# Splitting the row maxima after the transpose, on VectorE, instead of before it, on GpSimd

## The chip, the cores and the metric

The kernel runs on one core of a Trainium2 chip. The metric is the device time of one execution in microseconds (us), the median of three. The engines are called as in the profile: PE is TensorE, DVE is VectorE, ACT is ScalarE, POOL is GpSimd, SP is SyncE.

## The reference

A transformer block on x of shape (4, 1024, 256): `x + attention(xn) + experts(xn)` with `xn = layernorm(x)`. The part that the change touches is the attention, 16 heads of width 16:

```
scores = einsum('bhqd,bhkd->bhqk', q, k)
scores = where(causal, scores, -1e30) + alibi_bias
w = softmax(scores / sqrt(D))
ctx = einsum('bhqk,bhkd->bqhd', w, v)
```

The experts part routes each of 4096 tokens to 2 of 8 experts and adds their weighted outputs.

## The kernel before

The program has four stages: `project` (layernorm, q, k, v, router logits), `attend`, `experts`, `combine`. Only `attend` is touched. It works through 16 "quads" (a batch and 4 of the 16 heads), numbered t = 0 to 15. Each quad needs two passes over its scores.

The first pass finds each query's row maximum. Its work is cut into 18 items, k = 0 to 17, called (j, k) below, where j is how far the item's quad is ahead of the one in the loop. Every item holds 1024 columns of scores. PE computes them into one of two slots of `mpsum` (L890), and DVE takes the maximum along each row into `maxima` (L689: one custom instruction and a short accumulator read for each query tile, one or two in an item). The semaphore `m_ready` tells DVE that an item is there; `m_taken` tells PE that DVE has finished, so that PE can't start item n + 2 before DVE is through with item n.

Item k = 18 turns the maxima. `maxima` holds 128 queries by 32 (4 heads x 8 tiles) in f32. POOL negates them and splits them into three bf16 parts whose sum is the negated maximum, in five small instructions, each waiting for the one before (`split_maxima`, L643 to L657). PE multiplies all 96 columns with a bf16 identity (L878), which puts them, turned, into a buffer of the score ring. ACT copies them to `mparts` in SBUF (`turned`, L830). A DMA on the SP queue then writes them as three extra rows of `qs` (L600, `maxima_rows`), so that the second pass gets scores with the maximum already subtracted.

The second pass runs over 9 units for each quad, 4 heads each: PE computes 512 columns of scores into one of three buffers of `spsum` (L916), ACT takes the exponential into `probs` (L838), POOL masks the diagonal tiles (L666), and PE multiplies with the values (L936, the products of a unit are issued behind the scores of the unit after it). A user of the score ring waits for the release of the one three places before it (`score_buffer`, order in `SCORE_SEQ`).

The order on PE is written out by hand: the loop over a quad has 18 pairs, p = 0 to 17, two pairs to a unit. In pair p PE issues a head's scores, then the items of `PAIR_ITEMS[p]`, then the other head's scores, then products. `PAIR_ITEMS` is one item in each pair: (1, 8) to (1, 17) in pairs 0 to 9, (2, 0) to (2, 7) in pairs 10 to 17; item (1, 18) is put in front of (2, 2) in pair 12. DVE works through the same list, without k = 18. Behind every second item DVE does one step of the routing, which gives out work in the loops t = 0 to 5: one or two small instructions, each followed by a wait for its own semaphore. From t = 5 on POOL also issues indirect DMAs (L640).

Ahead of the loop stand the items (0, 0) to (0, 17) and (1, 0) to (1, 7), here numbered by quad; item (0, 18) comes behind (1, 1).

Of the kernel before, what the change touches and what calls it, by code (L numbers as in the profile page):

```python
# [108 lines left out]
def pair_items():  # L109

    first = NI - 1 - LEAD
    out = [[(1, LEAD + p)] for p in range(first)] + [[(2, k)] for k in range(LEAD)]
    out[first + 2].insert(0, (1, NI - 1))
    return out


# [11 lines left out]
def item_orders():  # L130


    seq = [(0, k) for k in range(NI - 1)] + [(1, 0), (1, 1), (0, NI - 1)] + [(1, k) for k in range(2, LEAD)]
    for t in range(B * NQ):
        for p, pair in enumerate(PAIR_ITEMS):
            seq += [COUNTS] * ((t, p) == COUNT_AT) + [(t + j, k) for j, k in pair if t + j < B * NQ]
    return {item: n for n, item in enumerate(item for item in seq if item[1] != NI - 1)}
# [17 lines left out]


SCORE_SEQ, SCORE_AT = score_slots()
T_UNIT, T_HEAD = next((n, h) for (_, n, h), after in zip(SCORE_SEQ[1:], SCORE_SEQ[2:]) if after == ("T", 1))


def head_buffers(nc, ctx):
# [357 lines left out]
def attend(nc, ins, scratch, keep, heads):  # L519
# [3 lines left out]
    with ExitStack() as ctx:  # L523
# [3 lines left out]
        probs = sb("probs", [P, PRING, 4, CH])  # L527
        junk = sb("junk", [P, 2, S], BF16)
        maxima = sb("maxima", [P, 2, 4, KT])
        mrest = sb("mrest", [P, 4 * KT])  # L530
        msplit = sb("msplit", [P, 3, 4 * KT], BF16)
        mparts = sb("mparts", [12 * KT, 2, P], BF16)
        ident_b = sb("ident_b", [P, P], BF16)
        room, early = keep["w_gu_room"], keep["route"]
        rank_of, tile_no, reset, ones, tri = (early[name] for name in ("rank_of", "tile_no", "reset", "ones", "tri"))
        logit, escale = keep["logits"][:, :, :], keep["escale"]
# [23 lines left out]
        t_taken = sem("t_taken")  # L560
        max_step = sem("max_step")
        max_split = sem("max_split")
        ident_set = sem("ident_set")
        s_ready = sem("s_ready")
        exp_done = sem("exp_done")
        masked = sem("masked")
# [13 lines left out]
        def wait_apart(eng, sem, value):  # L580


            eng.wait_ge(sem, value)
            eng.sem_inc(passed, 1)
# [11 lines left out]
        @block.sync  # L596
        def _(sp):
            def maxima_rows(n, hq):
                sp.wait_ge(t_taken, n + 1)
                sp.dma_start(qs[hq][R_MAX:ROWS, :, :], mparts[:, hq % 2, :]).then_inc(mrow_in[hq], 16)  # L600

            load_quad(sp, scratch, heads, 0, 1)
            maxima_rows(0, 0)
            load_quad(sp, scratch, heads, 0, 2)

            def body(t, b, hq, has):
                if has(3):
                    sp.wait_ge(pv_done, PRING + NU * t)
                    load_quad(sp, scratch, heads, *quad(b, hq, 3))
                if has(1):  # L610
                    maxima_rows(t + 1, (hq + 1) % NQ)
                if t == MAP_FROM:
                    sp.wait_ge(routed, 1)
                if MAP_FROM <= t < MAP_FROM + NE:
                    e = t - MAP_FROM
                    sp.dma_start(keep["w_gu"][:, e * DH:(e + 1) * DH], ins["w_gu"][:, e * DH:(e + 1) * DH]).then_inc(keep["w_gu_in"], 16)

            steps(sp, body)
            sp.wait_ge(entries_out, 16 * 2 * NT)
            sp.dma_start(keep["places"][:, :, :].rearrange("p s c -> p (s c)"), scratch["map"].rearrange("(p s) c -> p (s c)", p=P)).then_inc(keep["places_in"], 16)  # L620

        @block.gpsimd
        def _(pool):
            def body(t, b, hq, has):
                for j in range(1, NU + 1):
                    if j == NU and not has(1):
                        continue
                    mask_unit(NU * t + j, j % NU)
                    if j == T_UNIT - 1 and has(1):
                        split_maxima(t + 1)  # L630
                    if j in MAP_UNITS and t >= MAP_FROM:
                        map_entries(NU * t + j, len(MAP_UNITS) * (t - MAP_FROM) + MAP_UNITS.index(j))

            def map_entries(n, part):

                wait_apart(pool, exp_done, 4 * n + SRING)
                wait_apart(pool, routed, 1)
                for e in range(2 * part, min(2 * part + 2, 2 * NT)):
                    k, i = e % 2, e // 2
                    pool.indirect_dma_start(scratch["map"], bass.IndirectOffsetOnAxis(ap=keep["slot"][:, k, i:i + 1].bitcast(U32), axis=0),  # L640
                                            keep["entries"][:, k, i, :], None).then_inc(entries_out, 16)

            def split_maxima(t):  # L643

                top = maxima[:, t % 2].rearrange("p h q -> p (h q)")
                wait_apart(pool, m_taken, ITEM_NO[t, NI - 2] + 1 + RING)
                if t > 0:
                    pool.wait_ge(t_ready, t)
                pool.tensor_scalar(msplit[:, 0], top, -1.0, None, ALU.mult).then_inc(max_step, 1)  # L649
                pool.wait_ge(max_step, 4 * t + 1)  # L650
                pool.tensor_tensor(mrest[:, :], top, msplit[:, 0], ALU.add).then_inc(max_step, 1)
                pool.wait_ge(max_step, 4 * t + 2)
                pool.tensor_scalar(msplit[:, 1], mrest[:, :], -1.0, None, ALU.mult).then_inc(max_step, 1)
                pool.wait_ge(max_step, 4 * t + 3)
                pool.tensor_tensor(mrest[:, :], mrest[:, :], msplit[:, 1], ALU.add).then_inc(max_step, 1)
                pool.wait_ge(max_step, 4 * t + 4)
                pool.tensor_scalar(msplit[:, 2], mrest[:, :], -1.0, None, ALU.mult).then_inc(max_split, 1)  # L657

            def mask_unit(n, u):

                if not DIAG[u]:
                    return
                wait_apart(pool, exp_done, 4 * n + 4 + SRING)
                for c in DIAG[u]:
                    part = probs[:, u % PRING, :, c:c + P]
                    pool.affine_select(out=part, in_=part, compare_op=ALU.is_ge, fill=0.0, base=0,  # L666
                                       pattern=[[0, 4], [1, P]], channel_multiplier=-1).then_inc(masked, 1)

            pool.tensor_scalar(ident_b[:, :], keep["ident"][:, :], 1.0, None, ALU.mult).then_inc(ident_set, 1)
            split_maxima(0)  # L670
            mask_unit(0, 0)
            steps(pool, body)

        @block.vector
        def _(dve):
# [2 lines left out]

            def item(t, hq, k):

                n = ITEM_NO[t, k]
                slot = n % RING
                dve.wait_ge(m_taken, n + 1)
                if k == 0 and t >= 2:
                    dve.wait_ge(max_split, t - 1)
                wait_apart(dve, m_ready, n + 1)
                for h, qt, c in ITEMS[k]:
                    w = (qt + 1) * P
                    last = dve.tensor_tensor_reduce(junk[:, slot, c:c + w], mpsum[:, slot, c:c + w], keep["mask"][:, S - w:S], 1.0, 3 * NEG,  # L689
                                                    ALU.add, ALU.max, maxima[:, hq % 2, h, qt:qt + 1])  # L690
                last.then_inc(m_taken, 1)

            def routing():

# [111 lines left out]
            route = routing()  # L806
            for k in range(NI - 1):
                item(0, 0, k)
            for k in range(LEAD):
                item(1, 1, k)  # L810

            def body(t, b, hq, has):
                for p in range(PAIRS):
                    if (t, p) == COUNT_AT:
                        count_item()
                    for j, k in PAIR_ITEMS[p]:
                        if has(j) and k < NI - 1:
                            item(t + j, (hq + j) % NQ, k)
                    if p % 2 == 1:
                        next(route, None)  # L820
# [4 lines left out]
        def _(act):  # L825
            act.sem_inc(exp_done, SRING)

            def turned(t):
                act.wait_ge(t_ready, t + 1)
                act.activation(mparts[:, t % 2, :], spsum[0:12 * KT, SCORE_AT["T", t] % SRING, 0:P], ACT.Copy).then_inc(t_taken, 1)  # L830

            def exp(n, u, h):

                m = 4 * n + h
# [2 lines left out]
                    act.wait_ge(pv_done, n + 1)  # L837
                act.activation(probs[:, u % PRING, h], spsum[:, SCORE_AT["S", n, h] % SRING], ACT.Exp, scale=SCALE).then_inc(exp_done, 1)  # L838

            turned(0)  # L840
            for h in range(4):
                exp(0, 0, h)
            exp(1, 1, 0)
# [1 line left out]
            def body(t, b, hq, has):  # L845
                for j in range(1, NU + 1):
# [4 lines left out]
                    if j < NU or has(1):  # L851
                        for h in range(1 if j == 1 else 0, 4):
                            exp(n, u, h)
                            if (j, h) == (T_UNIT, T_HEAD) and has(1):
                                turned(t + 1)
                            if (j, h) == (3, 2):
                                act.wait_ge(low_done, t + 1)
                                act.activation(keep["ctxT"][:, ds(t, 1), 0:CH].rearrange("p a c -> p (a c)"), cpsum[:, :], ACT.Copy).then_inc(ctx_taken, 1)
# [8 lines left out]
        def _(pe):  # L867
            pe.sem_inc(pv_done, PRING)
            pe.sem_inc(ctx_taken, 1)
            pe.wait_ge(cleared, 1)  # L870
            pe.wait_ge(ident_set, 1)
            pe.wait_ge(const_in, 16 * 2 * NQ)

            def item(t, b, hq, k):
                if k == NI - 1:
                    score_buffer("T", t)
                    pe.wait_ge(max_split, t + 1)
                    pe.matmul(spsum[0:12 * KT, SCORE_AT["T", t] % SRING, 0:P], msplit[:, :, :].rearrange("p j m -> p (j m)"), ident_b[:, :],  # L878
                              start=True, stop=True).then_inc(t_ready, 1)
                    return  # L880
                n = ITEM_NO[t, k]
                slot = n % RING
# [62 lines left out]
                item(0, 0, 0, k)  # L945

            for k in range(LEAD):
                if k == 2:
                    item(0, 0, 0, NI - 1)
                item(1, 0, 1, k)  # L950
                if k == LEAD - 4:
# [452 lines left out]
```

## Time and profile before

| | |
|---|---|
| median of 3 runs | 864.38 us (864.07 to 864.82) |
| profiled execution | 864.07 us |
| its span, first to last instruction | 862.3 us |
| busy: PE / DVE / ACT / POOL | 93% / 65% / 56% / 51% of the span |
| mean granted TensorE clock | 0.958 of full speed |
| turned maxima 0 to 15 (L878) | at 138.8 to 539.8 us of the span |

The span is what the trace covers; 1.8 us of the profiled execution lie around it. PE's busy share is modelled from pipelined matmuls, so it says that PE had instructions under way, not that it ran at its peak.

### The profile page before, as it was taken

How to read it: one execution, taken by the hardware profiler on the slowest of the kernel's cores; microseconds unless marked ns; L12 is line 12 of the kernel's file. 1: busy time of each engine (PE TensorE's matmuls, PEld its weight loads, DVE VectorE, ACT ScalarE, POOL GpSimd, SP SyncE). 2: the span in 40 equal slices, each digit the busy share in tenths (PEclk: the TensorE clock that was granted, in tenths of full speed). 3: DMA queues.
4: the chain of work that ended last, by engine and by line, in shares of the span. 5: the costliest groups of instructions: out<-in, count | busy, mean ns of one | idle time of the engine just before them, and what ended most of it. 6: DMA issues, size and time to landing. Idle time of an engine off the chain costs nothing. (4 is left out here: it accounts for less than half of the span.)

```text
span 862.3 us, 18143 instructions
## 1 busy us (share of the span) xinstructions
PE 798.6 (93%) x6338; PEld 490.5 (57%) x6338; DVE 564.3 (65%) x1496; ACT 483.0 (56%) x1027; POOL 437.4 (51%) x559
## 2 busy tenths in 40 slices
PE   4999968999999999999999999838999999998697
PEld 2555512444443344444444444317999999997697
DVE  4767579999999988888888888002434343432377
ACT  1444402777777777777777778833333333333474
POOL 6666501222212166444565432233777777775497
PEclk9999955999999999999999999978999999999699
DMA  8899784976447755687755600029222222222595
GB/s 195 279 275 288 252 131 60 116 87 75 58 54 82 87 88 85 84 112 87 100 90 87 91 3 2 6 86 300 92 92 93 92 94 92 94 95 69 155 262 172
DMA packets 93649, 100.51 MB, mean 117 GB/s; under 512 B 32700, under 2 KB 74300, under 8 KB 93500
## 3 DMA queue, kind: packets, MB, share of 16 engines
q1 hardware_dynamic: 84600, 80.40, 47.4%
q0 software_dynamic: 8960, 18.95, 7.1%
q8 instruction: 52, 0.85, 0.5%
q14 instruction: 37, 0.30, 0.1%
HBM read 63.89 MB, written 35.00 MB: 115 GB/s over the span
## 5 line engine op out<-in xcount | busy, mean ns | idle before, releaser
L689 DVE CUSTOM_DVE_ANT_0 junk<-mpsum,mask 128x128 bf16<-128x128 f32 (+7 forms) x512 | 358.9, 754 | 46.6 <-issue 32.4
L838 ACT ACTIVATE probs<-spsum 128x512 f32<-128x512 f32 x576 | 315.1, 603 | 99.6 <-PE spsum L916 93.7
L916 PE MATMUL spsum<-qs,ks 105*128 105x512 bf16 (+3 forms) x768 | 200.5, 330 | 4.9 <-ACT probs L838 3.4
L890 PE MATMUL mpsum<-ks,qs 102*128 102x512 bf16 (+3 forms) x768 | 184.0, 344 | 15.3 <-DVE maxima L689 8.8
L936 PE MATMUL cpsum<-probs,vs 128*17 128x256 f32 (+2 forms) x2560 | 154.1, 361 | 2.0 <-POOL probs L666 1.7
L1109 PEld LDWEIGHTS gu<-xTs,w_now 128*128 128x128 f32 x1152 | 141.1, 193 | 4.4 <-issue 0.8
L1109 PE MATMUL gu<-xTs,w_now 128*128 128x128 f32 x1152 | 141.7, 277 | 0.3 <-issue 0.3
L666 POOL TENSOR_SCALAR_AFFINE_SELECT probs<-probs 128x512 f32<-128x512 f32 x128 | 79.1, 637 | 108.6 <-ACT probs L838 108.1
L890 PEld LDWEIGHTS mpsum<-ks,qs 102*128 102x128 bf16 x768 | 68.3, 100 | 95.1 <-DVE maxima L689 34.9
L916 PEld LDWEIGHTS spsum<-qs,ks 105*128 105x128 bf16 x768 | 67.0, 97 | 95.3 <-ACT probs L838 43.3
L936 PEld LDWEIGHTS cpsum<-probs,vs 128*17 128x17 f32 x2560 | 59.0, 96 | 83.2 <-issue 30.2
L1087 DVE TENSOR_TENSOR hT<-gu,gate 128x256 f32<-128x256 f32 x72 | 30.5, 424 | 109.2 <-ACT gate L1058 109.2
L1024 POOL DMA_INDIRECT rows<-xn_rows,places x72 | 82.8, 1150 | 27.9 <-issue 15.9
L1029 POOL DMA_INDIRECT expert_rows<-y,places x72 | 75.1, 1044 | 41.1 <-ACT y L1063 28.0
L1080 DVE COPY w_now<-w_gu 128x1024 f32 x72 | 50.1, 696 | 65.5 <-issue 65.5
L649 POOL TENSOR_SCALAR msplit<-maxima 128x32 bf16<-128x32 f32 x16 | 4.6, 289 | 160.9 <-DVE maxima L689 160.9
L1058 ACT ACTIVATE gate<-gu 128x256 f32<-128x256 f32 x72 | 27.6, 383 | 101.4 <-PE gu L1109 101.4
L1118 PE MATMUL yp<-w_down,hT 128*128 x288 | 74.2, 380 | 0.2 <-DVE hT L1087 0.2
L640 POOL DMA_INDIRECT slot_map<-entries,slot x64 | 62.5, 977 | 18.4 <-issue 14.2
L505 PE MATMUL qkpsum<-ctxT 128*128 128x512 f32 x128 | 60.3, 619 | 1.0 <-DVE ctxT L433 1.0
L1118 PEld LDWEIGHTS yp<-w_down,hT 128*128 128x128 f32 x288 | 49.1, 190 | 4.3 <-issue 0.6
L1063 ACT ACTIVATE y<-yp 128x256 f32<-128x256 f32 x72 | 27.6, 383 | 31.4 <-PE yp L1118 31.4
(122 smaller groups left out, 700.1 us busy)
## 6 DMA issues: line engine op xcount, KB each, us to landing
qk_parts<-ctxT SPq DMA_DIRECT2D x32, 384.0 KB, 3.8
qs<-qk_parts SPq DMA_DIRECT2D x96, 128.0 KB
ks<-qk_parts SPq DMA_DIRECT2D x96, 128.0 KB
yk<-expert_rows SPq DMA_DIRECT2D x32, 256.0 KB, 3.1
v_rows<-ctxT SPq DMA_DIRECT2D x8, 544.0 KB, 3.6
vs<-v_rows SPq DMA_DIRECT2D x16, 272.0 KB, 10.9
ctxT<-in_x SPq DMA_DIRECT2D x8, 512.0 KB, 6.2
xn_rows<-ctxT SPq DMA_DIRECT2D x8, 512.0 KB, 5.7
```

Source lines behind the costliest of these rows:

```text
L505: last = pe.matmul(qkpsum[:, q % 2], w_qk[:, dh, q], xT[:, par, dh], start=dh == 0, stop=dh == DH - 1)
L640: pool.indirect_dma_start(scratch["map"], bass.IndirectOffsetOnAxis(ap=keep["slot"][:, k, i:i + 1].bitcast(U32), axis=0), keep["entries"][ ...
L666: pool.affine_select(out=part, in_=part, compare_op=ALU.is_ge, fill=0.0, base=0, pattern=[[0, 4], [1, P]], channel_multiplier=-1).then_inc ...
L689: last = dve.tensor_tensor_reduce(junk[:, slot, c:c + w], mpsum[:, slot, c:c + w], keep["mask"][:, S - w:S], 1.0, 3 * NEG, ALU.add, ALU.ma ...
L838: act.activation(probs[:, u % PRING, h], spsum[:, SCORE_AT["S", n, h] % SRING], ACT.Exp, scale=SCALE).then_inc(exp_done, 1)
L890: last = pe.matmul(mpsum[:, slot, at + c:at + e], qs[hq][0:R_MAX, h, qt * P:(qt + 1) * P], ks[hq][0:R_MAX, h, c:e], start=True, stop=True)
L916: last = pe.matmul(spsum[:, SCORE_AT["S", n, h] % SRING, c:c + w], ks[hq][:, h, kt * P:(kt + 1) * P], qs[hq][:, h, q0:q0 + w], start=True, ...
L936: last = pe.matmul(cpsum[32 * h:32 * h + VW, q0 % CH:q0 % CH + w], vs[hq][:, kt, h], probs[:, u % PRING, h, c:c + w], start=i == 0 and (u, ...
L1024: pool.indirect_dma_start(rows[:, s % RR], None, scratch["xn"], bass.IndirectOffsetOnAxis(ap=places[:, s, 0:1].bitcast(U32), axis=0)).then ...
L1029: pool.indirect_dma_start(scratch["y"], bass.IndirectOffsetOnAxis(ap=places[:, s, 1:2].bitcast(U32), axis=0), y[:, s % RR], None).then_inc ...
L1109: last = pe.matmul(gu[:, s % 2, P * c:P * (c + 1)], w_now[:, s % 2, dh, P * c:P * (c + 1)], xT[:, s % 2, dh], start=dh == 0, stop=dh == DH ...
L1118: last = pe.matmul(yp[:, s % 2, 0:D], hT[:, s % 2, dh], w_down[:, ds(e * DH + dh, 1)].rearrange("p a c -> p (a c)"), start=dh == 0, stop=d ...
```

## The change

Item 18 keeps its place in the list of steps but its work moves. PE transposes the f32 maxima as they are (128 x 32 in, 32 x 128 out, with the f32 identity). DVE then makes the three bf16 parts from the transposed block in PSUM, in four instructions on 32 partitions x 128 columns, each behind a wait for the one before, and writes them straight to `mparts`; then it releases the DMA. POOL's five instructions, the bf16 identity and ACT's copy go. Item 18 is one pair earlier: in front of (2, 1) in pair 11 and, before the loop, in front of (1, 1). DVE now has it in its own list, so it stands between (2, 0) and (2, 1) there too.

```diff
-    out[first + 2].insert(0, (1, NI - 1))
+    out[first + 1].insert(0, (1, NI - 1))
...
-    seq = [(0, k) for k in range(NI - 1)] + [(1, 0), (1, 1), (0, NI - 1)] + [(1, k) for k in range(2, LEAD)]
+    seq = [(0, k) for k in range(NI - 1)] + [(1, 0), (0, NI - 1)] + [(1, k) for k in range(1, LEAD)]
...
             def maxima_rows(n, hq):
-                sp.wait_ge(t_taken, n + 1)
+                sp.wait_ge(max_split, n + 1)
                 sp.dma_start(qs[hq][R_MAX:ROWS, :, :], mparts[:, hq % 2, :]).then_inc(mrow_in[hq], 16)
...
-            def split_maxima(t):
-                top = maxima[:, t % 2].rearrange("p h q -> p (h q)")
-                wait_apart(pool, m_taken, ITEM_NO[t, NI - 2] + 1 + RING)
-                if t > 0:
-                    pool.wait_ge(t_ready, t)
-                pool.tensor_scalar(msplit[:, 0], top, -1.0, None, ALU.mult).then_inc(max_step, 1)
...
-                pool.tensor_scalar(msplit[:, 2], mrest[:, :], -1.0, None, ALU.mult).then_inc(max_split, 1)
...
             def item(t, hq, k):      # DVE
...
-                if k == 0 and t >= 2:
-                    dve.wait_ge(max_split, t - 1)
...
+                dve.wait_ge(t_ready, t + 1)
+                mT = spsum[0:4 * KT, SCORE_AT["T", t] % SRING, 0:P]
+                first, second, third = (mparts[4 * KT * j:4 * KT * (j + 1), hq % 2] for j in range(3))
+                rest = mrest[4 * KT:8 * KT, :]
+                dve.tensor_scalar(first, mT, -1.0, None, ALU.mult).then_inc(max_step, 1)
+                dve.wait_ge(max_step, 3 * t + 1)
+                dve.scalar_tensor_tensor(rest, mT, -1.0, first, ALU.mult, ALU.subtract).then_inc(t_taken, 1)
+                dve.wait_ge(t_taken, t + 1)
+                dve.tensor_copy(second, rest).then_inc(max_step, 1)
+                dve.wait_ge(max_step, 3 * t + 2)
+                dve.tensor_tensor(third, rest, second, ALU.subtract).then_inc(max_step, 1)
+                dve.wait_ge(max_step, 3 * t + 3)
+                dve.sem_inc(max_split, 1)
...
-            def turned(t):           # ACT
-                act.wait_ge(t_ready, t + 1)
-                act.activation(mparts[:, t % 2, :], spsum[0:12 * KT, SCORE_AT["T", t] % SRING, 0:P], ACT.Copy).then_inc(t_taken, 1)
...
             def item(t, b, hq, k):   # PE
                 if k == NI - 1:
                     score_buffer("T", t)
-                    pe.wait_ge(max_split, t + 1)
-                    pe.matmul(spsum[0:12 * KT, SCORE_AT["T", t] % SRING, 0:P], msplit[:, :, :].rearrange("p j m -> p (j m)"), ident_b[:, :],
-                              start=True, stop=True).then_inc(t_ready, 1)
+                    pe.wait_ge(m_taken, ITEM_NO[t, NI - 2] + 1 + RING)
+                    pe.transpose(spsum[0:4 * KT, SCORE_AT["T", t] % SRING, 0:P], maxima[:, hq % 2].rearrange("p h q -> p (h q)"), keep["ident"][:, :]).then_inc(t_ready, 1)
                     return
```

## Rows read from the trace of the kernel before

"Turned maxima n" is item 18 of quad n; items are called (j, k) as above. In the timeline a bracket gives the engine's idle time before the row and what ended it.

**Rows 1.** The page, part 1: busy time and share of the span.

```profile
PE 798.6 (93%) x6338; PEld 490.5 (57%) x6338; DVE 564.3 (65%) x1496; ACT 483.0 (56%) x1027; POOL 437.4 (51%) x559
```

**Rows 2.** Busy time in two stretches (columns: engine, us, instructions).

```profile
214.00:241.70 27.70, 27.14 (x273) 11.74 (x265) 25.69 (x80) 20.80 (x40) 6.29 (x13) 1.00 0.59 72
...
378.60:404.80 26.20, 26.05 (x259) 11.66 (x257) 22.45 (x65) 20.45 (x41) 14.09 (x21) 1.00 0.66 92
```

**Rows 3.** The waits from 150 to 300: total, times, longest.

```profile
PEld mpsum L890 <- DVE maxima L689: 17.7, 34, 1.3
```

**Rows 4.** The waits from 330 to 535: total, times, longest.

```profile
DVE junk L689 <- issue: 25.7, 63, 0.8
```

**Rows 5.** The timeline at turned maxima 7 and 14: start, duration, engine, line.

```profile
330.40 0.22 PE L878 MATMUL spsum<-ident_b,msplit 128*96 128x128 bf16 x1
...
514.04 0.22 PE L878 MATMUL spsum<-ident_b,msplit 128*96 128x128 bf16 x1
```

**Rows 6.** The timeline: weight loads that open three units around turned maxima 10.

```profile
406.04 0.10 PEld L916 LDWEIGHTS spsum<-qs,ks 105*128 105x128 bf16 x1 [0.42 <-ACT probs L838]
...
408.87 0.10 PEld L916 LDWEIGHTS spsum<-qs,ks 105*128 105x128 bf16 x1 [0.42 <-ACT probs L838]
...
411.92 0.11 PEld L916 LDWEIGHTS spsum<-qs,ks 105*128 105x128 bf16 x2 [0.42 <-ACT probs L838]
```

**Rows 7.** The timeline of DVE there: item (2,0) ends, item (2,1).

```profile
408.31 0.08 DVE L689 DVE_READ_ACCUMULATOR2_ANT maxima<- 128x1 f32 x1
408.31 1.08 DVE L689 CUSTOM_DVE_ANT_0 junk<-mpsum,mask 128x896 bf16<-128x896 f32 x1
...
409.53 0.08 DVE L689 DVE_READ_ACCUMULATOR2_ANT maxima<- 128x1 f32 x1
```

**Rows 8.** The timeline there: PE's weight load for item (2,3).

```profile
409.96 0.53 PEld L890 LDWEIGHTS mpsum<-ks,qs 102*128 102x128 bf16 x3
```

**Rows 9.** The timeline: an item's last DVE instruction and the PE load behind it.

```profile
163.11 0.08 DVE L689 DVE_READ_ACCUMULATOR2_ANT maxima<- 128x1 f32 x1
...
163.25 0.33 PEld L890 LDWEIGHTS mpsum<-ks,qs 102*128 102x128 bf16 x3 [0.39 <-DVE maxima L689]
```

**Rows 10.** The timeline of DVE: two chained small operations and the next item.

```profile
212.42 0.19 DVE L740 TENSOR_TENSOR w_gu<-w_gu 128x32 f32<-128x32 f32 x1
212.64 0.18 DVE L741 TENSOR_SCALAR w_gu<-w_gu 128x32 f32<-128x32 f32 x1
213.04 1.09 DVE L689 CUSTOM_DVE_ANT_0 junk<-mpsum,mask 128x896 bf16<-128x896 f32 x1 [0.22 <-DVE w_gu L741]
```

**Rows 11.** Groups by line and shape, 150 to 360: busy, mean ns.

```profile
L689 DVE CUSTOM_DVE_ANT_0 junk<-mpsum,mask 128x128 bf16<-128x128 f32 x31 | 8.8, 285 | 0.0
...
L736 DVE TENSOR_TENSOR w_gu<-w_gu 128x256 f32<-128x256 f32 x2 | 1.1, 572 | 0.0
...
L717 DVE TENSOR_TENSOR w_gu<-w_gu 128x256 f32<-128x256 f32 x2 | 0.8, 422 | 0.0
...
L762 DVE TENSOR_SCALAR w_gu<-w_gu 128x8 f32<-128x8 f32 x1 | 0.2, 167 | 0.0
```

**Rows 12.** The same view of the whole span, the cast of 512 columns.

```profile
L448 DVE CAST ctxT<-ctxT 128x512 bf16<-128x512 f32 x32 | 14.2, 444 | 1.1
```

**Rows 13.** The timeline at turned maxima 6: DVE's last read, PE's load for (2,3).

```profile
304.17 0.08 DVE L689 DVE_READ_ACCUMULATOR2_ANT maxima<- 128x1 f32 x1
...
304.74 0.53 PEld L890 LDWEIGHTS mpsum<-ks,qs 102*128 102x128 bf16 x3
```

**Rows 14.** The timeline of DVE in the prologue: items (1,0), (1,1), (1,2).

```profile
138.13 0.08 DVE L689 DVE_READ_ACCUMULATOR2_ANT maxima<- 128x1 f32 x1
...
139.37 0.08 DVE L689 DVE_READ_ACCUMULATOR2_ANT maxima<- 128x1 f32 x1
140.19 0.96 DVE L689 CUSTOM_DVE_ANT_0 junk<-mpsum,mask 128x768 bf16<-128x768 f32 x1 [0.74 <-issue]
```

**Rows 15.** Groups by line and shape, whole span: a transpose of f32 on PE.

```profile
L1222 PE MATMUL backT<-ident,ctxn 128*128 128x128 f32 x64 | 10.6, 293 | 2.7 <-DVE ctxn L1281 2.7
```

More of the change, by code:

```diff
@@ L157 @@
 SCORE_SEQ, SCORE_AT = score_slots()
-T_UNIT, T_HEAD = next((n, h) for (_, n, h), after in zip(SCORE_SEQ[1:], SCORE_SEQ[2:]) if after == ("T", 1))
 def head_buffers(nc, ctx):
@@ L529, in attend @@
         maxima = sb("maxima", [P, 2, 4, KT])
-        mrest = sb("mrest", [P, 4 * KT])
-        msplit = sb("msplit", [P, 3, 4 * KT], BF16)
+        mrest = sb("mrest", [8 * KT, P])
         mparts = sb("mparts", [12 * KT, 2, P], BF16)
-        ident_b = sb("ident_b", [P, P], BF16)
         room, early = keep["w_gu_room"], keep["route"]
@@ L562, in attend @@
         max_split = sem("max_split")
-        ident_set = sem("ident_set")
         s_ready = sem("s_ready")
@@ L628, in body @@
                     mask_unit(NU * t + j, j % NU)
-                    if j == T_UNIT - 1 and has(1):
-                        split_maxima(t + 1)
                     if j in MAP_UNITS and t >= MAP_FROM:
@@ L641, in map_entries @@
                                             keep["entries"][:, k, i, :], None).then_inc(entries_out, 16)
-            def split_maxima(t):
-                top = maxima[:, t % 2].rearrange("p h q -> p (h q)")
-                wait_apart(pool, m_taken, ITEM_NO[t, NI - 2] + 1 + RING)
-                if t > 0:
-                    pool.wait_ge(t_ready, t)
-                pool.tensor_scalar(msplit[:, 0], top, -1.0, None, ALU.mult).then_inc(max_step, 1)
[L650 to L656, printed above, removed]
-                pool.tensor_scalar(msplit[:, 2], mrest[:, :], -1.0, None, ALU.mult).then_inc(max_split, 1)
             def mask_unit(n, u):
@@ L667, in mask_unit @@
                                        pattern=[[0, 4], [1, P]], channel_multiplier=-1).then_inc(masked, 1)
-            pool.tensor_scalar(ident_b[:, :], keep["ident"][:, :], 1.0, None, ALU.mult).then_inc(ident_set, 1)
-            split_maxima(0)
             mask_unit(0, 0)
@@ L679, in item @@
             def item(t, hq, k):
-                n = ITEM_NO[t, k]
-                slot = n % RING
-                dve.wait_ge(m_taken, n + 1)
-                if k == 0 and t >= 2:
-                    dve.wait_ge(max_split, t - 1)
[L686 to L691, printed above, removed]
+                if k < NI - 1:
+                    n = ITEM_NO[t, k]
+                    slot = n % RING
+                    dve.wait_ge(m_taken, n + 1)
+                    wait_apart(dve, m_ready, n + 1)
+                    for h, qt, c in ITEMS[k]:
+                        w = (qt + 1) * P
+                        last = dve.tensor_tensor_reduce(junk[:, slot, c:c + w], mpsum[:, slot, c:c + w], keep["mask"][:, S - w:S], 1.0, 3 * NEG,
+                                                        ALU.add, ALU.max, maxima[:, hq % 2, h, qt:qt + 1])
+                    last.then_inc(m_taken, 1)
+                    return
+                dve.wait_ge(t_ready, t + 1)
[11 more added lines that the diff above has]
+                dve.sem_inc(max_split, 1)
             def routing():
@@ L808, in _ @@
                 item(0, 0, k)
-            for k in range(LEAD):
+            item(1, 1, 0)
+            item(0, 0, NI - 1)
+            for k in range(1, LEAD):
                 item(1, 1, k)
@@ L816, in body @@
                     for j, k in PAIR_ITEMS[p]:
-                        if has(j) and k < NI - 1:
+                        if has(j):
                             item(t + j, (hq + j) % NQ, k)
@@ L838, in exp @@
                 act.activation(probs[:, u % PRING, h], spsum[:, SCORE_AT["S", n, h] % SRING], ACT.Exp, scale=SCALE).then_inc(exp_done, 1)
-            turned(0)
             for h in range(4):
@@ L853, in body @@
                             exp(n, u, h)
-                            if (j, h) == (T_UNIT, T_HEAD) and has(1):
-                                turned(t + 1)
                             if (j, h) == (3, 2):
@@ L870, in _ @@
             pe.wait_ge(cleared, 1)
-            pe.wait_ge(ident_set, 1)
             pe.wait_ge(const_in, 16 * 2 * NQ)
@@ L947, in _ @@
             for k in range(LEAD):
-                if k == 2:
+                if k == 1:
                     item(0, 0, 0, NI - 1)
```

## The prediction

> **What bounds the kernel now.** I read the page's busy shares first, then stretches of the attention, then the waits there, then single instructions around one turned block of maxima. The shares say little: PE is at 93%, DVE at 65% of the span [rows 1]. By stretches the attention falls in two. While the routing steps run, DVE is busy for 25.69 of 27.70 us [rows 2], and most of the rest is the 0.22 us behind each routing step before the next item may start [rows 10]: some nine such gaps in a quad's 18 pairs are 2.0 us, so DVE has nothing to spare. PE waits for it there: 17.7 us in 34 waits [rows 3]. That holds for the loops t = 0 to 5. From there on a quad takes 26.23 us (turned maxima 7 to 14, (514.04 - 330.40) / 7 [rows 5]). DVE is busy for 22.45 of 26.20 us [rows 2] and starved: 25.7 us in 63 waits in which no release is shown, over some 7.8 quads, so 3.3 us in each [rows 4]. PE has instructions under way for 26.05 of 26.20 us; ACT is busy for 20.45 [rows 2]. So DVE sets the pace first, then PE, at a granted clock of 1.00 in both.
>
> **What leaves, and what it gave.** POOL's split runs beside all this; POOL is busy for 6.29 and 14.09 us of the two stretches [rows 2], and nobody but the turn waits for it. Taking it away gives nothing by itself. PE's matmul in bf16 is in a unit of 3.05 us (408.87 to 411.92), the unit before took 2.83 (406.04 to 408.87) [rows 6]: item 18 costs PE's queue 0.22 us. ACT's copy (part of the same 0.22) leaves an engine with idle time.
>
> **What DVE gets.** Four instructions of 128 columns, on 32 partitions. No row shows just these; the nearest are: the maximum over 128 columns from PSUM, 285 ns; 8 columns, 167 ns; 256 columns from SBUF, 422 ns [rows 11]; a cast of 512 columns, 444 ns [rows 12]. Between 8 and 256 columns the straight line gives 167 + 255 x 120 / 248 = 290 ns, which agrees with the 285. I take 0.285 for each of the three arithmetic ones. For the copy to bf16 I take the line from 167 (8 columns) to 444 (512): 0.235. Sum 1.09 us. Between chained instructions the waits cost little: one starts 0.22 after another that lasts 0.19 [rows 10], so 0.03 for each of three gaps. Behind the last there is 0.22 before the next item [rows 10]. In all 1.09 + 0.09 + 0.22 = 1.40 us for each block.
>
> The ends for this: four instructions at the 8-column price give 4 x 0.167 + 0.09 + 0.22 = 0.98. If each chained wait cost the full 0.22 it would be 1.40 + 3 x 0.19 = 1.97. Should the three with SBUF inputs also run as slowly as L736 beside L717 (572 against 422 ns for one shape [rows 11]), 0.45 more: 2.42. I stay by 1.40, since its rows are the nearest in length and in form.
>
> The Trainium skill, VectorE: DVE Perf Modes, section Rules for kernel authors, says of chained DVE operations that their count matters and not their semaphores, since the pipeline drains behind each anyhow. By that rule alone the block would cost its four durations, 1.09 us, and the whole change some 4.6 us less than I forecast below. The trace agrees between chained operations, within 0.03 us, but shows 0.22 us before the next item, whose waits are for other engines' semaphores too [rows 10]; I go by the row.
>
> **Who is behind it.** DVE's list has (2,0), block, (2,1). Behind the block wait (2,1) and all later items; PE may not start item (2,3) before (2,1) is taken, and behind (2,3) in PE's queue stand the last scores of that unit, the products, and everything else. The block is ready in time: PE's transpose needs only that (1,17) is taken, the release that PE's load for (2,1) waits for anyway (163.25 at block 1 [rows 9]), and PE then has the time of (2,0) on DVE to do it in: 1024 columns, more than the 1.08 us of 896 columns [rows 7]. On PE it is now an f32 transpose, recorded in two parts, 293 ns each for the similar L1222 [rows 15]; I put 0.2 to 0.5 us on it. It lies in the unit ahead of (2,3), hence under the wait computed next, and not beside it.
>
> Where PE sets the pace (blocks 7 to 14, eight of them, all alike by the constant 26.23 us): (2,0) ends on DVE at 408.31 to 408.39 and (2,1) follows at once, until 409.61 [rows 7]. PE loads for (2,3) at 409.96 [rows 8]. The load follows the release by 0.06 us where it waits for it (163.19 to 163.25 [rows 9]). Now (2,1) would end at 409.61 + 1.40 = 411.01, the load come at 411.07: 1.11 us later than it does. The slack that hides DVE work today is 409.96 - 409.61 - 0.06 = 0.29 us, no more. The items behind find DVE catching up from its 3.3 us, so one stall of 1.11 a block: 8 x 1.11 = 8.88 us. PE's own saving of 0.22 in the later unit is inside this figure, since the load's time is set by DVE alone.
>
> Block 6 comes just after the routing's end: (2,1) ends at 304.25, the load is at 304.74 [rows 13]; 304.25 + 1.40 + 0.06 - 304.74 = 0.97 us.
>
> Blocks 1 to 5 are where DVE has no idle time at all: each costs its full 1.40, 7.00 us. PE's wait for POOL's split disappears there, but it isn't what is late; DVE is.
>
> Block 0, ahead of the loop: (1,0) ends at 138.13, then comes the block, 139.53; (1,1) takes 139.45 - 138.14 = 1.31, so (1,2) starts at 140.84, not 140.19, since PE's wait for the split holds it back today (0.74 us idle) [rows 14]. 0.65 us, if none is caught up behind it. The DMA of the rows leaves about when it does now.
>
> Block 15 has no items behind it (no quad 16), and DVE is free: 0.
>
> Moving item 18 a pair earlier costs nothing apart from the place on DVE: as shown, its only release is one that the item behind it needs too. The SP queue's DMA leaves no later in any block after 0 relative to what needs it, and three pairs lie between.
>
> **Sum.** 8.88 + 0.97 + 7.00 + 0.65 + 0 = 17.50 us. The profiled execution took 864.07 us (span 862.3 and 1.8 around it); with the change 881.6. The median of the runs is 0.31 above it: 881.9.
>
> **Rivals.**
> The same mechanism but dearer (A2): each chained wait on DVE costs 0.22, so a block 1.97. Fifteen blocks (0 to 14) feel the 0.57: 8.6 more, 890.5. For it: an item that follows a routing step does pay 0.22. Against: the chained rows.
> Hidden where PE is the bound (B): the stall at (2,3) is made good again within the quad, since the first load of each unit is released by ACT today (0.42 us idle [rows 6]) and so some of PE's time is latency, not work. Then blocks 6 to 14 cost nothing and 7.65 remain: 872.0. Against: each later instruction of PE keeps its place behind (2,3), and 26.05 of 26.20 us have work under way.
> Not slower (C): DVE's chain falls into its own idle time, and the queue of PE is 0.22 shorter for blocks 1 to 15, -3.3: 861.1. The place is the gap before PE's load of (2,3), the point from which it decides is 0.29 us of added DVE time. For it: 3.3 us of idle DVE in a late quad. Against: in blocks 1 to 5 there is no idle time to fall into, and even the low end, 0.98, is over three times the slack.
>
> **Chances.** Forecast 0.62, A2 0.13, B 0.13, C 0.12. The time is that of the forecast, 881.9. The range leaves out C and what lies beyond A2: from B, 872.0, to A2, 890.5. From no change this kernel's measurement can tell about 0.2%, 1.7 us. Faster has two thirds of C, 0.08; within 0.2% the rest of it, where only part of the 3.3 us comes, 0.04; slower 0.88.
>
> **What would show it.** In the changed kernel's profile: four new instructions of DVE, 0.24 to 0.29 us each, with gaps near 0.03 (else A2, or the low end); from the end of (2,0) to the start of (2,1) 1.40 us; PE's load for (2,3) with an idle time of about a microsecond released by the maxima line in the late quads (none: B or C); the quads' period 26.23 + 1.1 = 27.3 us late and 1.4 us longer while the routing runs; DVE's idle of 3.3 us a late quad still largely there. I am wrong if the late period stays at 26.2, or if DVE had time in the early loops that the gaps of 0.22 hide.

## The result, and the profile after

The changed kernel takes 880.73 us (median, 879.84 to 881.36), the one before 864.60 beside it: a ratio of 1.0176 with a 95% interval of 1.0163 to 1.0191. It is slower by 16.1 us; forecast were 17.5 (881.9, range 872.0 to 890.5). The changed kernel's profiled execution took 878.63 us with a span of 876.8, so its trace shows 14.5 us of difference. The stages behind the attention, which the change doesn't touch, happened to be 1.5 us shorter there, taken together; the attention accounts for 16.0, as the table below shows.

The page, part 1, of the changed kernel, to be read against [rows 1]:

```profile
PE 801.6 (91%) x6338; PEld 489.4 (56%) x6338; DVE 580.4 (66%) x1560; ACT 484.0 (55%) x1011; POOL 407.5 (46%) x478
```

POOL has lost 30 us of busy time, DVE gained 16, and the span grew by 14.5: the work moved to the busier engine of the two. The busy time in two stretches of the changed kernel (columns as in [rows 2]; the second is one quad, the first is as long as in [rows 2], while a quad there now takes 28.6 to 29.4 us):

```profile
214.00:241.70 27.70, 26.00 (x252) 11.17 (x254) 25.48 (x77) 20.32 (x38) 4.92 (x8) 1.00 0.54 65
393.00:420.10 27.10, 26.25 (x263) 11.59 (x257) 23.46 (x68) 20.53 (x39) 12.65 (x17) 1.00 0.65 91
```

In the first, PE's busy time fell from 27.14 to 26.00 us of 27.70, while DVE's stayed near 25.5: DVE sets the pace there and PE waits more. In the second DVE's rose from 22.45 to 23.46 of a quad which is now 27.1 us long. DVE in the late quads still has 3.6 us of 27.1 without work, so the block isn't too much for DVE. That it stands in the wrong place is what e3 will show.

Around block 10, the timeline of the changed kernel. The rows answer [rows 7]: PE's transpose is done, (2,0) ends on DVE, then come the block and (2,1).

```profile
418.75 0.27 PE L861 MATMUL spsum<-ident,maxima 128*32 128x128 f32 x1
...
419.81 0.08 DVE L664 DVE_READ_ACCUMULATOR2_ANT maxima<- 128x1 f32 x1
419.81 0.27 DVE L672 TENSOR_SCALAR mparts<-spsum 32x128 bf16<-32x128 f32 x1
420.12 0.28 DVE L674 SCALAR_TENSOR_TENSOR mrest<-spsum,mparts 32x128 f32<-32x128 f32 x1
420.43 0.22 DVE L676 CAST mparts<-mrest 32x128 bf16<-32x128 f32 x1
420.68 0.28 DVE L678 TENSOR_TENSOR mparts<-mrest,mparts 32x128 bf16<-32x128 f32 x1
421.29 1.09 DVE L664 CUSTOM_DVE_ANT_0 junk<-mpsum,mask 128x896 bf16<-128x896 f32 x1 [0.33 <-DVE mparts L678]
...
422.52 0.08 DVE L664 DVE_READ_ACCUMULATOR2_ANT maxima<- 128x1 f32 x1
```

From the end of (2,0) to the start of (2,1) it is 421.29 - 419.81 = 1.48 us, which was 0 before. The four instructions start 0.31, 0.31 and 0.25 apart, gaps of 0.03 to 0.04, and 0.33 follow the last. The transpose ended at 419.02, 0.79 before DVE came to it, so it held nothing up. PE's load for item (2,3), the answer to [rows 8], is now behind a wait:

```profile
422.65 0.33 PEld L872 LDWEIGHTS mpsum<-ks,qs 102*128 102x128 bf16 x3 [1.19 <-DVE maxima L664]
422.66 0.61 PE L872 MATMUL mpsum<-ks,qs 102*128 102x512 bf16 x3 [0.70 <-DVE maxima L664]
```

The waits of the changed kernel from 345 to 550 us (total, times, longest) have a row that the kernel before had none of in [rows 4]'s stretch:

```profile
PEld mpsum L872 <- DVE maxima L664: 8.3, 7, 1.2
```

It is this one wait, once a quad. Early, block 1, where DVE never idles:

```profile
166.10 0.27 DVE L672 TENSOR_SCALAR mparts<-spsum 32x128 bf16<-32x128 f32 x1
...
167.59 1.09 DVE L664 CUSTOM_DVE_ANT_0 junk<-mpsum,mask 128x896 bf16<-128x896 f32 x1 [0.33 <-DVE mparts L678]
```

1.49 us again, and nothing to absorb it.

**By quads.** ACT copies the low half of each quad's context once (L858 before). The start of that copy in a trace, minus its start in the kernel before, is how late the kernel has become by the middle of the quad; its growth from quad to quad is the price of one block. All in us:

| price of | forecast | changed kernel | e1 | e2 | e3 | e5 | e6 | e7 | e8 | e9 | e10 | e11 |
|---|---|---|---|---|---|---|---|---|---|---|---|---|
| blocks 1 to 5, mean | 1.40 | 1.41 | 0.13 | 0.60 | 1.23 | 0.17 | 1.52 | 1.87 | 1.41 | 0.13 | 0.00 | 0.15 |
| block 6 | 0.97 | 0.73 | 1.90 | -0.19 | 0.02 | 2.29 | 0.82 | 0.91 | 0.75 | -0.48 | -0.46 | -0.47 |
| a late block, median of 7 to 13 | 1.11 | 0.87 | 2.01 | 0.12 | 0.32 | 1.91 | 1.10 | 1.19 | 1.00 | 1.13 | -0.16 | -0.16 |

For the changed kernel the start of quad 0 adds 1.20 (0.53 of it are there before block 0: its DVE finished item (0,17) at 137.40, the kernel before at 136.87), block 14 adds 0.88 and block 15 -0.02: 1.20 + 7.07 + 0.73 + 6.98 - 0.02 = 15.96 us. e4 is told by itself. The means over blocks 1 to 5 hide unlike blocks in e1, e2, e7 and e11, which is told with these runs.

### The profile page after: what moved, and what is told of

Its sections match the earlier page's. It is cut to its first block and busy times, and to the rows that moved or that the text cites. A ratio compares the mean times of both kernels' runs of the same rounds, so it can differ in the third digit from the quotient of the medians.

```text
span 876.8 us, 18100 instructions
## 1 busy us (share of the span) xinstructions
PE 801.6 (91%) x6338; PEld 489.4 (56%) x6338; DVE 580.4 (66%) x1560; ACT 484.0 (55%) x1011; POOL 407.5 (46%) x478
## 5 line engine op out<-in xcount | busy, mean ns | idle before, releaser
L898 PE MATMUL spsum<-qs,ks 105*128 105x512 bf16 (+3 forms) x768 | 198.4, 330 | 4.8 <-ACT probs L825 3.4
L1011 POOL DMA_INDIRECT expert_rows<-y,places x72 | 81.1, 1127 | 48.7 <-ACT y L1045 48.7
L1006 POOL DMA_INDIRECT rows<-xn_rows,places x72 | 69.7, 968 | 27.9 <-PE tp L1079 18.0
L380 POOL TENSOR_TENSOR ctxT<-ctxT 128x512 bf16<-128x512 f32 x32 | 34.9, 1090 | 20.4 <-DVE ctxT L447 19.9
```

The costliest lines, as they stand in the source:

```text
L898: last = pe.matmul(spsum[:, SCORE_AT["S", n, h] % SRING, c:c + w], ks[hq][:, h, kt * P:(kt + 1) * P], qs[hq][:, h, q0:q0 + w], start=True, ...
L1006: pool.indirect_dma_start(rows[:, s % RR], None, scratch["xn"], bass.IndirectOffsetOnAxis(ap=places[:, s, 0:1].bitcast(U32), axis=0)).then ...
L1011: pool.indirect_dma_start(scratch["y"], bass.IndirectOffsetOnAxis(ap=places[:, s, 1:2].bitcast(U32), axis=0), y[:, s % RR], None).then_inc ...
```

## The experiments

Theory: a block costs what it takes out of DVE's list just ahead of an item that PE will need, beyond PE's slack there. Rivals: PE's f32 transpose, its earlier place, or the hand-over between engines costs the time, whoever splits.

**e1. The split off DVE.** The f32 transpose and pair 11 stay.

```diff
+            def turned(t):      # ACT
+                act.activation(mneg[:, t % 2, :], spsum[0:4 * KT, ...], ACT.Copy, scale=-1.0).then_inc(t_taken, 1)
...
+            def split_maxima(t):      # POOL, 32 x 128, four instructions
+                pool.wait_ge(t_taken, t + 1)
+                if issued[0]:
+                    pool.wait_ge(entries_out, 16 * issued[0])
```

> The changed kernel with its f32 transpose and its place in pair 11, but the split off VectorE: ACT copies the transposed block, negated, to SBUF and POOL makes the three parts there, 32 partitions x 128 columns. Theory (the time is the 1.48 us that the block takes out of DVE's list between (2,0) and (2,1)): near the kernel before, 863.5 to 866. Rival (PE's f32 transpose or its earlier place costs the time): it stays near the changed kernel, 875 or more. In the late quads the theory expects the period 26.2 us again, the rival 27.1.

Measured: 881.76 us (1.0201 of the kernel before, 1.0181 to 1.0221). By the whole time the rival has won; the quads say otherwise. Blocks 1 to 5 fall from 1.41 to 0.13 on average (block 1 still costs 0.50, block 2 gives 0.26 back, the others cost 0.00 to 0.22), and it is only from block 6 on, where POOL has its indirect DMAs as well, that 1.9 to 2.0 us a quad are lost. A timeline of a late quad of e1 shows to whom:

```profile
417.10 0.53 POOL L651 TENSOR_SCALAR mparts<-mneg 32x128 bf16<-32x128 f32 x1 [10.67 <-ACT mneg L836]
...
420.16 1.04 POOL L641 DMA_INDIRECT slot_map<-entries,slot  x1 [0.92 <-ACT probs L844]
...
423.21 0.13 PEld L940 LDWEIGHTS cpsum<-probs,vs 128*17 128x17 f32 x8 [0.65 <-POOL probs L667]
...
426.84 0.35 PEld L940 LDWEIGHTS cpsum<-probs,vs 128*17 128x17 f32 x16 [1.31 <-POOL probs L667]
```

POOL's split starts behind the turn, its indirect DMAs behind that, and the masks behind those: PE's products wait 0.65 and 1.31 us for POOL. One stall has been taken away and another put in its place, so this run could not tell the theories apart in the late quads.

**e2. One instruction in place of four.**

```diff
-                dve.tensor_scalar(first, mT, -1.0, None, ALU.mult).then_inc(max_step, 1)
...
+                dve.tensor_scalar(first, mT, -1.0, None, ALU.mult).then_inc(t_taken, 1)
                 dve.wait_ge(t_taken, t + 1)
...
-                dve.tensor_tensor(third, rest, second, ALU.subtract).then_inc(max_step, 1)
```

> The changed kernel with only the first of the four VectorE instructions; the second and third part of the maxima stay zero, set once. The block then takes 0.27 + 0.33 = 0.60 us of DVE. Theory: late quads hide up to 1.48 - 0.87 = 0.61 us, so nothing remains of 0.87 there; blocks 1 to 5 pay 0.60 each, 3.0; ahead of the loop 1.20 - 0.88 = 0.3. In all 864.6 + 3.3 = 867.9. Rival (a constant price of the turn, whatever stands behind it on DVE): at least 0.5 a block stays everywhere, 872 or more.

Measured: 868.25 us (1.0048; 1.0031 to 1.0065). As the theory had it, 867.9: 0.60 early and 0.12 late. The transpose, its place and the hand-over are all in this kernel, and a late quad pays 0.12. By the slack of 0.51 and the 0.11 of the removed wait (both worked out below) a block of 0.60 should be free there, so at most some 0.14 are left for these three. (The early blocks aren't alike: block 2 costs 0.16, block 3 1.00, the others 0.60 to 0.62.)

**e3. Pair 12**, in the loop only: `out[first + 2].insert(0, (1, NI - 1))`.

> The changed kernel with item 18 back in front of (2, 2) in pair 12, in the loop only. Theory: the early quads pay the same (DVE has no idle time wherever it stands); in the late quads DVE idles 0.3 us before (2, 2), but then the release of (2, 3) to PE comes late instead of (2, 1): 413.75 against 413.02, so about 0.75 a block in place of 0.87. 9 x 0.12 less than the changed kernel: 879.6. Rival (the move a pair earlier is what costs): at least half comes back, below 873.

Measured: 873.70 us (1.0103; 1.0086 to 1.0120), neither the theory's 879.6 nor below the rival's 873. Half the loss is gone for one pair. The timeline of DVE around the block in a late quad of e3:

```profile
416.76 0.28 DVE L672 TENSOR_SCALAR mparts<-spsum 32x128 bf16<-32x128 f32 x1
...
417.63 0.28 DVE L678 TENSOR_TENSOR mparts<-mrest,mparts 32x128 bf16<-32x128 f32 x1
...
418.24 0.96 DVE L664 CUSTOM_DVE_ANT_0 junk<-mpsum,mask 128x768 bf16<-128x768 f32 x1 [0.33 <-PE mpsum L872]
```

The block lies where DVE would have stood idle for (2,2). I had allowed 0.3 us for that, but worked the rest out from PE's slack as I had for the forecast, which is too small by 0.22 (below). That explains half of the 0.43 by which the expected 0.75 a late block missed; the other half is open. Early, a block costs 1.3 for 1.5: it follows a routing step there (0.03 us between them), whose own 0.22 us of waiting ahead of the next item is then, as far as these rows show, not paid as well.

**e4. The kernel before with item 18 in pair 11**, the split still on POOL: `out[first + 1].insert(0, (1, NI - 1))`.

> The kernel before with nothing but item 18 moved to pair 11 (the split still on POOL, bf16, ahead of the turn). Theory: PE then reaches the turn 1.7 us before POOL's split is done: late blocks about 1.7 each, 15; blocks 1 to 5 some 1.2 each through item (2, 1) reaching DVE late, 6. 864.6 + 21 = 885. Rival (the place is free in this kernel as well): 864 to 866.

Measured: 893.56 us (1.0335; 1.0313 to 1.0357), 8.6 more than the theory's 885. The direction and the late price are the theory's: 1.62 us a quad. Blocks 1 to 3 cost 1.57, 0.57 and 1.62 where I had 1.2, and blocks 4 to 6 cost 3.0 to 3.2 and block 15 2.66, which I had not foreseen. In these four, PE's granted clock fell from 1.00 to 0.50 of full speed (from 2.4 to 1.2 GHz) for 3.4 to 3.5 us, from 252.2, 282.9, 313.6 and 566.2 us on. Each fall came less than 0.7 us behind the end of a wait of PE for POOL's split, of 2.08, 2.05, 1.94 and 1.92 us; behind the waits in the other blocks the clock stayed at 1.00. So such a block pays for its wait and then for work at half the clock. The first of these waits:

```profile
251.56 0.23 PE L878 MATMUL spsum<-ident_b,msplit 128*96 128x128 bf16 x1 [2.08 <-POOL msplit L657]
```

The timeline in a late quad of e4 shows POOL's last instruction and PE waiting for it:

```profile
398.24 0.29 POOL L657 TENSOR_SCALAR msplit<-mrest 128x32 bf16<-128x32 f32 x1
398.64 0.12 PEld L878 LDWEIGHTS spsum<-ident_b,msplit 128*96 128x96 bf16 x1 [1.95 <-ACT probs L838]
398.67 0.23 PE L878 MATMUL spsum<-ident_b,msplit 128*96 128x128 bf16 x1 [1.49 <-POOL msplit L657]
```

So the earlier place isn't free where POOL has five instructions to do between the maxima and the turn.

**e5. As e1, in pair 12**, and POOL's split ahead of its unit's masks.

```diff
-    out[first + 1].insert(0, (1, NI - 1))
+    out[first + 2].insert(0, (1, NI - 1))
...
-                    mask_unit(NU * t + j, j % NU)
                     if j == T_UNIT and has(1):
                         split_maxima(t + 1)
+                    mask_unit(NU * t + j, j % NU)
```

> As the run with the split on POOL behind the f32 transpose, but item 18 in pair 12 and POOL's split behind its indirect DMAs of unit 6 and ahead of the mask of unit 7. In the run in pair 11 blocks 1 to 5 cost only 0.13 us each in place of 1.4, and the late quads paid 2.0 each because PE's products waited 0.65 and 1.31 us for POOL's masks. Theory (DVE's list sets the price, those 2.0 are POOL's queue): the POOL waits go, late 0 to 0.5 a quad, 864 to 869. Rival (f32 transpose on PE or the three engines' hand-over costs by itself): late stays above 1.5 a quad, 878 or more.

Measured: 880.66 us (1.0185; 1.0164 to 1.0205). Not the theory's 864 to 869. Blocks 1 to 5 are at 0.17 (block 1 at 0.54), late ones at 1.91 with a scatter of 0.91 to 2.27, and again the stalls are others' than DVE's. In a late quad of e5:

```profile
420.66 0.53 POOL L651 TENSOR_SCALAR mparts<-mneg 32x128 bf16<-32x128 f32 x1 [2.24 <-DMA slot_map<-entries,slot]
...
425.39 0.39 PE L920 MATMUL spsum<-qs,ks 105*128 105x512 bf16 x1 [1.13 <-DMA qs<-mparts]
```

In e1, e5 and e9 the split works in partitions 32 to 63 of `mrest` and the code has it wait until all indirect DMAs issued so far have landed (the `wait_ge` in e1's cut), here for 2.24 us; so the DMA of the rows comes late and PE waits 1.13 us for it.

**e6. Pair 13.** `out[first + 3].insert(0, (1, NI - 1))`

> The changed kernel with item 18 in pair 13, in front of (2, 3). Theory (what counts is the DVE item behind the block: DVE starts (2, 3) without idle time, as it did (2, 1), while it idles 0.3 ahead of (2, 2)): late about 0.85 a block as in the changed kernel, early 1.5: 879 to 881. Rival (the later the place, the cheaper): at or below the 873.7 of pair 12.

Measured: 882.55 us (1.0200; 1.0180 to 1.0220). The price falls from pair 11 to 12 and rises again at 13, late 0.87, 0.32, 1.10. That refutes "the later the cheaper". The theory had 0.85 late, 0.25 less. The timeline in a late quad of e6 shows where that comes from:

```profile
424.00 0.64 POOL L644 TENSOR_SCALAR_AFFINE_SELECT probs<-probs 128x512 f32<-128x512 f32 x1 [2.80 <-ACT probs L825]
...
424.18 0.60 DVE L678 TENSOR_TENSOR mparts<-mrest,mparts 32x128 bf16<-32x128 f32 x1
```

The last of the block's four instructions takes 0.60 us in place of 0.28, in block 6 and all eight late blocks, and each time it runs beside a mask of POOL (0.64 us); in pair 11 and in pair 12 (e3) it takes 0.28 in every block. Without these 0.32 us a late block would cost 0.78 by my estimate (1.10 - 0.32), near the 0.85. So even at that price pair 13 is dearer than pair 12, and a place on DVE has to be judged by what POOL does at that moment, too.

**e7. Five instructions.** One more of the first kind, chained like the others:

```diff
+                dve.tensor_scalar(mrest[0:4 * KT, :], mT, -1.0, None, ALU.mult).then_inc(max_step, 1)
+                dve.wait_ge(max_step, 4 * t + 1)
```

> The changed kernel with one more VectorE instruction ahead of the four (the same negation, written to scratch), so a block of 1.48 + 0.30 = 1.78 us. Theory: beyond the slack each added us of DVE time is an us of the kernel, in blocks 0 to 14: 15 x 0.30 = 4.5 more than the changed kernel's 880.7, 885.2. Rival (part of it is still hidden in the late quads): under 2.5 more.

Measured: 884.60 us (1.0233; 1.0210 to 1.0250), 3.9 us above the changed kernel where the theory had 4.5, or 3.5 when each is taken against the kernel before beside it (865.01 and 864.60). By quads: 1.19 late for 0.87, and 1.82 for 1.51 in block 1, so +0.32 and +0.31 for one more instruction of 0.27 and its gap. (The early mean of 1.87 holds a block 5 of 2.58: PE's granted clock fell to 0.50 there for 3.4 us from 287.0 on, 1.1 us behind the end of a wait of 1.59 for the maxima. Waits of 1.60 and 1.57 in blocks 1 and 4 had no such fall behind them.) Past the slack, an us of DVE is an us of the kernel.

**e8. The third wait ahead of (2,0)**, put back into the changed kernel:

```diff
+                    if k == 0 and t >= 2:
+                        dve.wait_ge(max_split, t - 1)
```

> The changed kernel with the third wait of DVE ahead of each (2, 0) put back (the kernel before had it; the value is long reached). (2, 0) started 0.89 us behind PE's matmul for it before and 0.78 after. Theory: the wait by itself costs 0.11 us, so the late period grows from 27.11 to 27.2, 1 us or so in all. Rival: the start of (2, 0) has another cause and the period stays 27.11.

One execution, 881.37 us, which shows nothing of an effect of this size, but the quads do: late 1.00 for 0.87, all seven alike within 0.01. DVE's (2,0) in e8, where the idle ahead of it was 0.29 in the changed kernel and 0.41 in the one before:

```profile
418.50 1.22 DVE L666 CUSTOM_DVE_ANT_0 junk<-mpsum,mask 128x1024 bf16<-128x1024 f32 x1 [0.41 <-PE mpsum L874]
```

**e9. e1 with the indirect DMAs moved** to units without masks:

```diff
-MAP_FROM = 5
+MAP_FROM = 6
...
-MAP_UNITS = (6, 7, 8, 9)
+MAP_UNITS = (2, 3, 4, 5)
```

> The kernel with the split on POOL behind the f32 transpose in pair 11, and POOL's indirect DMAs moved out of the units with masks: units 2 to 5 of the quads 6 to 13 in place of units 6 to 9 of the quads 5 to 12. Theory (the 2.0 us that each late quad paid there were POOL's queue, not the transpose, its place or the hand-over): with the queue free the late quads pay 0 to 0.3, so 863 to 867. Rival (transpose, place or hand-over): late stays at 1.5 or more, 876 or more.

Measured: 873.56 us (1.0107; 1.0090 to 1.0124). Again between the two: in the waits from 345 to 550 us PE's loads for the products wait 2.5 us for masks (24.7 in e1), and a new stall has come, 7.8 us of PE's loads for the DMA of the rows. Late blocks are unlike, 0.38 to 1.40. In a late quad of e9:

```profile
415.32 0.53 POOL L651 TENSOR_SCALAR mparts<-mneg 32x128 bf16<-32x128 f32 x1 [3.11 <-DMA slot_map<-entries,slot]
...
420.06 0.39 PE L920 MATMUL spsum<-qs,ks 105*128 105x512 bf16 x1 [1.28 <-DMA qs<-mparts]
```

**e10. The kernel before with the indirect DMAs moved**, to units 3 to 6.

> The kernel before with only POOL's indirect DMAs moved, to units 3 to 6 of the quads 6 to 13. It is the control of the run beside it, and a possible gain: PE's products wait 0.46 us for a mask once in each late quad, and that unit is 3.01 us long in place of 2.84. Theory: up to 0.17 x 8 = 1.4 us less, 863.4; the rival, that nothing waits for it: 864.6.

Measured: 862.94 us against 865.16 beside it: 0.9976, 0.9964 to 0.9987. It is faster than the kernel before, by 0.16 us in each late quad and 0.46 at block 6. PE's loads for the products, which waited 2.8 us in 6 waits for a mask from 345 to 550 us in the kernel before, wait 0.2 once.

**e11. e9 without the wait for the indirect DMAs**: POOL reads partitions 0 to 31 alone, with one instruction more.

```diff
-                rest = mrest[4 * KT:8 * KT, :]
+                rest = mrest[0:4 * KT, :]
...
-                if issued[0]:
-                    pool.wait_ge(entries_out, 16 * issued[0])
...
+                pool.tensor_scalar(mlow[:, :], rest, 1.0, None, ALU.mult).then_inc(max_step, 1)
...
+                pool.tensor_tensor(third, rest, mlow[:, :], ALU.subtract).then_inc(max_split, 1)
```

> As the run with the indirect DMAs moved, but POOL's split reads partitions 0 to 31 alone (one instruction more, five), so that it needn't wait until the indirect DMAs have landed. In that run POOL waited 3.1 us for them in each late quad, and PE then 1.56 us for the DMA of the rows. Theory (f32 transpose, place and copy by ACT cost nothing; all that was left late was this wait): late quads 0 to 0.3 above the kernel before, the whole 862.5 to 866. Rival: with the wait gone late quads still pay 1 us or more, 872 or more.

Measured: 864.31 us against 865.16: 0.9993, 0.9979 to 1.0008. In its waits from 345 to 550 us, PE's for the rows have shrunk to:

```profile
PEld spsum L921 <- DMA qs<-mparts: 0.3, 1, 0.3
```

e9 and e11 differ by that wait and by the one instruction more that it takes to do without it, and the late price goes from 1.13 to -0.16, the very figure of e10, which has the old split. So with DVE and POOL both out of the way, the f32 transpose, pair 11 and the extra hand-over cost nothing in a late quad. Early, something does cost in e11: its quad 0 is 0.82 late and block 1 costs 0.89, which keeps its whole time (864.31) above that of e10 (862.94). Through which wait isn't shown. With e2 and the early quads of e1 that settles the main part: what the change costs is the place of 1.48 us in DVE's list.

## Why the prediction was right, and where it was off

- **DVE bounds the early quads.** Held: 7.07 us for five blocks, 7.00 forecast. One thing was overlooked: block 2 cost 1.05, not 1.40 (the others 1.48 to 1.52). In its quad a counting step comes in on PE and DVE, and DVE idled 0.35 us in front of (2,2), 0.21 in the changed kernel; the remaining 0.3 weren't traced. Four blocks at 1.5 and one at 1.05 happen to average the forecast, which is luck.
- **The block's duration.** 1.40 forecast, 1.48 measured. The four instructions were put at 0.285, 0.285, 0.235, 0.285 and took 0.274, 0.280, 0.217, 0.283 (the copy once 0.43, at block 6); the gaps were right; the last gap is 0.33 and not the 0.22 of [rows 10]. One more semaphore instruction stands in it; that this is the reason wasn't tested by itself.
- **The rule of the Trainium skill** (VectorE: DVE Perf Modes, Rules for kernel authors) that operations count and not semaphores: between chained operations the trace agrees, 0.03 us. Ahead of the next item it doesn't, 0.33 us, and a third wait alone, in e8, cost 0.12 of start and 0.13 a quad. The measurement decides: by the four durations alone a block would be 1.05 us.
- **Slack in front of (2,3), the term that was mis-sized.** Forecast 0.29 us, so 1.11 a late block; measured 0.87. The timelines show why, first the kernel before, then the changed one (PE's matmul for (2,0), DVE's (2,0), and before also PE's load and matmul for (2,3); the changed kernel's pair of them is shown above, at 422.65 and 422.66):

```profile
406.27 0.60 PE L890 MATMUL mpsum<-ks,qs 102*128 102x512 bf16 x2
...
407.16 1.22 DVE L689 CUSTOM_DVE_ANT_0 junk<-mpsum,mask 128x1024 bf16<-128x1024 f32 x1 [0.41 <-PE mpsum L890]
...
409.96 0.53 PEld L890 LDWEIGHTS mpsum<-ks,qs 102*128 102x128 bf16 x3
...
410.18 0.60 PE L890 MATMUL mpsum<-ks,qs 102*128 102x512 bf16 x3
```

```profile
417.88 0.60 PE L872 MATMUL mpsum<-ks,qs 102*128 102x512 bf16 x2
...
418.66 1.23 DVE L664 CUSTOM_DVE_ANT_0 junk<-mpsum,mask 128x1024 bf16<-128x1024 f32 x1 [0.29 <-issue]
```

  The slack was taken from the weight load at 409.96 [rows 8]. The load runs ahead: the matmul behind it began only at 410.18, as PE was still in the scores before. In the changed kernel load and matmul start together, 422.65 and 422.66. So 0.22 more were free, 0.51 in all. The second part is that (2,0) starts 0.11 earlier on DVE, its third wait having gone (0.78 in place of 0.89 behind PE's matmul). 1.48 - 0.11 - 0.51 = 0.86. The forecast had costed that removed wait at nothing; e8 shows 0.13 a quad. Eight blocks: 6.98 for 8.88. These 1.90 us are more than the whole difference between 17.5 and 16.1; that the totals lie closer is partly luck, the 0.53 us ahead of block 0.
- **Block 6**: 0.73 for 0.97. Here too PE's matmul began 0.21 behind its load (304.95 for 304.74). But the block took 1.69 us, its copy 0.43 in place of 0.22, so that alone doesn't give the 0.73. **Block 15**: -0.02 for 0.
- **Block 0**: 0.65 forecast. 0.67 after the 0.53 us by which the attention's first items were late already. That 0.53 is scatter: in the other twelve traces item (0,17) ends between 136.72 and 137.08, whatever the kernel. e3, e6 and e8 have the changed kernel's order ahead of the loop, and their block 0, counted in the same way, costs 0.36 to 0.43. So the 0.65 was hit in one trace and was too high in three.
- **Rivals.** A2, the dearer chained waits, fell by the gaps of 0.03. B, that late stalls are made good within the quad, fell by 0.87 a quad and by e7's full slope. C, that DVE's chain falls into idle time, fell by the sign; e2 shows that its point from which the cost decides exists in the late quads, but at 0.5 to 0.6 us, and even one instruction (0.60) is more than the early quads can take.

## What to carry to other kernels

Where an engine that feeds another through a ring of two has 14% idle time, that isn't where a new block may go: what counts is the slack ahead of the consumer's next need at that place in the list, here 0.5 us, and one pair further on the same block costs a third as much in the late quads and about half over the whole kernel. Read the slack from where the matmul begins, not from its weight load. And work that is moved to an idle engine brings its own queue: each of e1, e5 and e9 took away one wait and showed the next, and only the price by quads, not the total, told what had been removed.

## What the runs showed that I had not expected

- A wait whose value is long reached still costs DVE 0.11 to 0.13 us where it is the third ahead of an instruction for which PE has only just finished (start of (2,0) 0.89 against 0.78 us behind the matmul; e8 against the changed kernel).
- POOL takes 0.53 us for 32 partitions x 128 columns (f32 to bf16) where it took 0.29 for 128 partitions x 32, the same 4096 elements.
- Moving POOL's indirect DMAs to other units made the kernel before 0.24% faster, by 0.16 us a late quad (e10).
- In e6 the last instruction of the block took DVE 0.60 us in place of 0.28 in each of nine blocks, with a mask of POOL running beside it; in block 2 the copy took 0.66 for 0.22, beside one as well.
- PE's granted clock fell from 2.4 to 1.2 GHz for 3.4 to 3.5 us in five quads (four of e4, one of e7), each time within 1.1 us behind a wait of PE of 1.59 to 2.08 us. These blocks were 0.8 to 1.6 us dearer than their neighbours.
